# An audio-tower layer on eight cores: another interleaving of the two token halves and the weight pieces

### What does this kernel compute?

```python
h = tok(x)                                  # convolutions, two layer norms, feed-forward, max over 3 tokens
h = h + attn(layernorm(h))                  # linear attention with decay, 8 heads, running state over tokens
h = h + ffn(layernorm(h))                   # the experts below
def ffn(flat):                              # flat is normalised once more
    out = swiglu(flat @ shared_in_w.T) @ shared_out_w.T + shared_out_b
    comb, cnt = top2_of_4_experts_in_the_better_of_2_groups(flat)
    h_expert = swiglu(flat @ expert_in_w.T)
    routed = cnt @ expert_out_bias
    for e in range(8):
        routed = routed + comb[:, e:e + 1] * (h_expert @ expert_out_weight[e].T)
    return out + routed
```

### What was edited?

The four strings are exchanged; no instruction is added or taken away, and each half keeps the order of its own steps.

```diff
 ORDERS = dict(
-    PE="00w101010011010011010010001001001010001001101010100111001101000011111101110101111",
-    ACT="00101010011110001010001000101000100001110011011000101101010010111011111001101111",
-    DVE="00w11001w10w1w000w11w01w0w01000011w0010001w000w01100101011100111100101001111101100101111011",
-    POOL="0101001001100w1101000100w00101w100ww00w101001w100w10001111010110100111011011010110101111",
+    PE="00w101010011010010110010001001001010001000111101010101010101000010111011011111111",
+    ACT="00101011001011000110000110000101110010000110100101001110010010110010111110111111",
+    DVE="010w0101w0ww1w00w0111001w010100w001w01010100w000100110w111011011000110001001011010111111111",
+    POOL="010101110000110w0101w010w0101www01010100w00w11111100010010010011000110101001001010110111111",
 )
```

More of the change, by code:

```diff
@@ L95 @@
 ORDERS = dict(
-    PE="00w101010011010011010010001001001010001001101010100111001101000011111101110101111",
-    ACT="00101010011110001010001000101000100001110011011000101101010010111011111001101111",
-    DVE="00w11001w10w1w000w11w01w0w01000011w0010001w000w01100101011100111100101001111101100101111011",
-    POOL="0101001001100w1101000100w00101w100ww00w101001w100w10001111010110100111011011010110101111",
+    PE="00w101010011010010110010001001001010001000111101010101010101000010111011011111111",
+    ACT="00101011001011000110000110000101110010000110100101001110010010110010111110111111",
+    DVE="010w0101w0ww1w00w0111001w010100w001w01010100w000100110w111011011000110001001011010111111111",
+    POOL="010101110000110w0101w010w0101www01010100w00w11111100010010011000110101001001010110111111",
 )
```

### What did one profiled run look like?

The page is one execution under the profiler, slowest core; times in us unless marked ns, Lnnn a source line. Parts: engine busy times, 40 slices in busy tenths (PEclk is TensorE's granted clock), DMA queues, the critical chain, the costliest instruction groups (busy, mean ns, idle before and its releaser), DMA issues.

```text
span 96.7 us, 1766 instructions; the slowest of 8 cores (95.9 to 96.7 us)
## 1 busy us (share of the span) xinstructions
PE 90.3 (93%) x617; PEld 69.6 (72%) x617; DVE 59.4 (61%) x189; ACT 49.9 (52%) x153; POOL 35.0 (36%) x63
## 2 busy tenths in 40 slices
PE   6999998999999999999887999999999999999950
PEld 4464786878988575498534598999789789888740
DVE  4601052774999868785499579885734957283281
ACT  5034697556869601931258467356662699044400
POOL 4700303622327934115100042143304395609950
PEclk9999999999999999999999999999999999999997
DMA  2989920000000000000000000000000000000021
GB/s 31 251 231 293 310 112 7 0 0 0 0 3 3 7 0 0 0 0 0 0 0 0 7 0 0 0 7 0 0 3 0 0 3 27 0 27 7 0 73 32
DMA packets 1750, 3.47 MB, mean 36 GB/s; under 512 B 333, under 2 KB 1483, under 8 KB 1613
## 3 DMA queue, kind: packets, MB, share of 16 engines
q1 hardware_dynamic: 1597, 3.31, 12.6%
q10 hardware_dynamic: 144, 0.04, 0.2%
HBM read 2.97 MB, written 0.38 MB: 35 GB/s over the span
## 4 chain that ended last, share of the span: by engine, by line
PE 78%; DVE 10%; ACT 7%; issue 1%; POOL 1%; DVEq 0%
PE PS L390 7%; PE PS L571 6%; PE PS L715 6%; PE PS L717 5%; PE PS L716 5%; PE PS L666 4%; PE PS L404 3%; PE PS L671 3%; PE PS L592 3%; PE PS L667 3%; PE PS L685 3%; PE PS L427 3%; PE PS L611 2%; ACT squares L738 2%; PE PS L416 2%; PE PS L448 2%
## 5 line engine op out<-in xcount | busy, mean ns | idle before, releaser
L390 PE MATMUL PS<-busy 128*128 128x256 f32 x75 | 13.6, 307 | 0.0
L390 PEld LDWEIGHTS PS<-busy 128*128 128x128 f32 x75 | 10.4, 193 | 2.6 <-issue 2.2
L335 POOL TENSOR_TENSOR rstd<-var,weights 128x3 f32<-128x3 f32 x6 | 5.4, 898 | 18.8 <-ACT squares L738 18.8
L326 POOL TENSOR_TENSOR w_lo<-split_staged,w_hi 128x384 fp32r<-128x384 f32 x8 | 8.1, 1032 | 6.5 <-DVE w_hi L953 6.5
L715 PE MATMUL PS<-w_hi,h_hi 128*128 128x512 f32 (+1 forms) x26 | 10.0, 386 | 0.0
L717 PE MATMUL PS<-w_hi,h_lo 128*128 128x512 f32 (+1 forms) x26 | 9.8, 377 | 0.0
L716 PE MATMUL PS<-w_lo,h_hi 128*128 128x512 f32 (+1 forms) x26 | 9.7, 374 | 0.0
L883 ACT ACTIVATE scores<-PS,comb 128x128 f32<-128x128 f32 x20 | 5.7, 369 | 6.2 <-PE PS L717 6.2
L571 PE MATMUL PS<-q_own,k 64*128 64x512 f32 x24 | 7.8, 639 | 1.2 <-DVE scores L1035 1.0
L1035 DVE TENSOR_TENSOR scores<-PS,weights 128x512 f32<-128x512 f32 x12 | 7.7, 684 | 0.3 <-PE PS L571 0.2
L1177 DVE SCALAR_TENSOR_TENSOR held<-PS,comb,held 128x128 f32<-128x128 f32 x12 | 4.2, 346 | 5.8 <-PE PS L717 5.7
(11 more groups left out here) (211 smaller groups left out, 222.7 us busy)
## 6 DMA issues: line engine op xcount, KB each, us to landing
split_staged<-wsplit SPq DMA_DIRECT2D x1, 1536.0 KB, 10.0
weights<-wpack SPq DMA_DIRECT2D x1, 705.0 KB, 7.7
out<-held SPq DMA_DIRECT2D x4, 64.0 KB
weights<-wpack SPq DMA_DIRECT2D x1, 225.0 KB, 3.1
x<-x_cm SPq DMA_DIRECT2D x1, 192.5 KB, 2.9
x<-x_cm SPq DMA_DIRECT2D x1, 183.5 KB, 4.8
out<-held SPq DMA_DIRECT2D x1, 63.0 KB
out<-held SPq DMA_DIRECT2D x1, 55.0 KB
```

What stands on the lines that cost most here:

```text
L326: TT(w_lo[:, cols], staged[:, cols], w_hi[:, cols].bitcast(F32), ALU.subtract).then_inc(w_low, 1)
L335: TT(rstd[c][:, :], var[c][:, :], w("halfneg"), ALU.pow).then_inc(s["rstd_ready"], 1)
L390: mm(PS[:, CB * c + FREE_BANK[name], 0:BUSY], busy[:, 0:D], busy[:, :], start=True, stop=True)
```

### What were the times without the change?

| | |
|---|---|
| time, median of 2 runs (98.23 to 98.43) | 98.33 us |
| the profiled execution's own time | 98.52 us |
| its span on the slowest core | 96.7 us |
| TensorE busy | 90.3 us (93%) |
| VectorE busy | 59.4 us (61%) |
| ScalarE busy | 49.9 us (52%) |
| GpSimd busy | 35.0 us (36%) |
| share of the chain that ended last: PE, DVE, ACT | 78%, 10%, 7% |
| granted TensorE clock, mean of the slowest core | 0.993 |

### Faster or slower?

The edit cost 4.3% of the run time.

| | before | after |
|---|---|---|
| time, median | 98.55 us | 102.91 us |
| ratio after to before, 95% interval | | 1.0427 (1.0368 to 1.0486) |
| span of the profiled execution, slowest core | 96.7 us | 101.2 us |
| spans of the eight cores | 95.9 to 96.7 us | 96.5 to 101.2 us |
| TensorE busy on the slowest core | 90.3 us | 94.1 us |

The account below looks back on a forecast made before the run. The prediction took TensorE, busy 93% of the span, to bound the kernel. Its terms, -0.6 (copies) - 0.6 (middle) + 0.3 (end) = -0.9 us, gave 97.4 us, range 95.6 to 98.9 us.

Parts of the forecast that it names:

- Masked q copies: Half 0's masked q copies on VectorE, slowed while GpSimd formed low weight pieces: at best 1.1 us won, 0.6 us counted.
- The worry that two weight pieces would still collide with them: w1 and w2 still start just ahead of the q copies, so 0.6 us was counted instead of 1.1 us.
- The middle: Between 36 and 60 us, TensorE's waits of 0.76 and 0.55 us: finer interleaving may save half of 1.3 us, 0.6 us.
- The two stretches that the prediction cited: 36 to 50 us and 50 to 60 us, where TensorE was said to lose 0.76 us and 0.55 us.
- The end: Half 1's six expert steps, now alone, nearly even between matmuls and emptying banks: 0.3 us of waits added.
- The strongest way to the other side: Copies collide as before, lone expert steps wait 0.3 us at five steps, no middle gain: 99.8 us, under 2% slower.
- Its next sum: That case with another 0.5 us lost: 100.4 us; slower by over 2% was given a chance of 0.06.

### Why was the prediction wrong?

The main cause of the measured outcome: half 1's cum step, behind which half 1's first masked scores stand in VectorE's order, had stood behind half 0's attention output (its at step) on VectorE and ScalarE and was moved ahead of half 0's t0 on both. This turned TensorE's two waits of 0.48 and 0.55 us for half 1's masked scores into one of 1.59 us. Behind it the granted clock fell from its upper to its lower level, 2.4 to 1.2 GHz, on seven of eight cores of the profiled execution, for up to 13.6 us, and the slowest core's span grew from 96.7 to 101.2 us. With this step alone moved, the kernel of before took 103.16 us in place of 98.55; with this step alone put back, the changed kernel took 98.14 us in place of 102.91; with its orders as they are and twelve filler matmuls in the wait, 98.35 us.

Point by point:

- **Masked q copies, forecast 0.6 us won, at best 1.1: right in the copies, too large in what they are worth.** The prediction took the time by which VectorE's copies ran too long as time that TensorE lost. The copies did become short: VectorE's shortest, median and longest took 407, 415 and 646 ns, where before the change the longest took 1,156, and on core 0 half 0's two took 0.97 us in place of 2.02. The worry that two weight pieces would still collide with them was nearly needless: on core 0 they ran from 28.19 to 30.17 us and the copies began at 29.74, so they met for 0.4 us. After the change, VectorE's copies on core 0:

```profile
L1013 DVE TENSOR_SCALAR q_own<-q,weights x4: 407/415/646, 29.7 to 39.4; 128x384 f32<-128x384 f32 x4
```

  But TensorE had its fillers and the small matmuls of L554 and L559 to do meanwhile, and had waited only 0.19 us for the copies. Core 0 before, then after:

```profile
31.58 0.37 PE L559 MATMUL PS<-logl,weights 128*128 128x16 f32 x2
32.14 1.13 PE L571 MATMUL PS<-q_own,k 64*128 64x512 f32 x4 [0.19 <-DVE q_own L1013]
```

```profile
31.25 0.37 PE L559 MATMUL PS<-logl,weights 128*128 128x16 f32 x2
31.55 1.13 PE L571 MATMUL PS<-q_own,k 64*128 64x512 f32 x4
```

  From the start of L559 to the first scores it is 0.56 us before and 0.30 after, so 0.26 us was won, and 0.23 to 0.26 on every core.

  The Trainium skill, page "SBUF — State Buffer", section "SBUF: two separate sides", says that GpSimd and a VectorE instruction that runs in a 2-port mode or has two SBUF inputs share a pair of ports as an exclusive lock, so that the later one stands still. No row names the mode of these copies. The trace before the change agrees for VectorE in what it lost: beside four weight pieces that GpSimd ran back to back in 4.13 us, two copies took 2.02 us, and mostly clear of such pieces 0.97 us.

- **The middle, forecast 0.6 us won: this is the step that failed.** It took the 0.76 and 0.55 us that TensorE waited between 36 and 60 us as time that a finer interleaving could only shorten, by half, and put most of it down to half 0's residual on VectorE. Only the 0.55 us ahead of half 1's s2 stood behind the residual; 0.48 us, ahead of its s1, stood behind half 1's cum step, and 0.29 us was a wait for ScalarE. The masks of s1, for which s2 waits, stay behind the residual after the change, and it is made no sooner. What came sooner was the work ahead of the wait, so the waits grew from 1.32 to 1.88 us, and s2 started 4.58 us after half 0's output projection in both kernels. No wait was shortened: with the cum step put back and the rest of the new orders kept, the waits were 0.28, 0.48 and 0.55 us as before. And a wait was priced at its own length. Its real price was the clock: core 0, where it fell for longest, took 4.7 us more than core 5, which ran the same program at a mean clock of 0.995.

- **The clock stood in no term.** The two stretches that the prediction cited showed a granted clock of 1.00, and every term was worked out at that level. Nothing asked whether TensorE's idle time there could cost the level itself, in a kernel whose fillers do no other work than to keep TensorE busy. The Trainium skill, page "TensorE: Matmul & The Clock Gate", section "What's actually happening", has a gate with two settings, set by how busy TensorE has been of late, and checks that run free of the kernel's start. The trace agrees with the two settings: 1.00 and 0.50 where a stretch lies wholly on one side. It fits the free-running checks too, without proving them: equal waits of 1.59 us were followed by 13.6 us at the low clock on core 0, some 3 us on core 1, and none on core 5.

- **The end, forecast 0.3 us lost, as half 1's expert steps, now alone, wait for their banks.** Near: on core 5, at full clock, its expert steps e0 to e4 took 91.02 - 83.72 = 7.30 us, where five steps of 1.38 us are 6.90, so 0.4 us went beyond the matmuls. Before the change, on core 5 too, the seven steps that ended there took 90.39 - 80.58 = 9.81 us, against 9.66. The loss is about 0.25 us.

- **The strongest way to the other side, 99.8 us.** It was built from collisions and bank waits, and so lacked the one mechanism that mattered. The range ended at 98.9 us, below this case itself. (Its next sum is off by a little: 0.5 us more gives 100.3 us, not 100.4.)

Without the fall of the clock the direction would have been right and the size too large: the same orders with the cum step put back were 0.36% faster than before, 0.35 us, where 0.9 us had been forecast. The time would then have lain within the range, but partly by luck: the middle's waits stayed as they were, the copies gave less than half of their term, and these two with the loss at the end come to about nothing. Where the other 0.3 us came from was not looked into.

### What carries over to other kernels?

On a TensorE-bound kernel, price a wait twice: by how much it delays what stands behind it, and by what a granted clock of 0.50 behind it would cost; here 0.56 us more of waiting delayed nothing by itself and cost over 4 us through the clock. An engine's time on the chain is not yet what can be won there: look how long TensorE itself waited, here 0.19 us for copies that ran 1.1 us too long. Before reordering the engines that feed TensorE, look for the wait whose end doesn't move; making the work ahead of it earlier only lengthens it. A few fillers in such a wait cost nothing and can hold the clock (here six were enough). The spans and clocks of all cores are to be looked at first, as a single core can hide the loss (core 5 took 96.5 us).

### What did the runs show of the hardware that was not expected?

- A wait of 1.59 us, the same on all eight cores to 0.01 us, was followed by 13.6 us at half clock on one core, by some 10 us on four, by some 3 us on two and by none on one. Which cores lost most changed from execution to execution; the time of the kernel is that of its slowest core, so it was slow in each of 11 executions (102.39 to 103.54 us).
- A single filler (recorded as 0.38 us) in the middle of the wait, which cut it into 0.82 and 0.37 us, did not hold the clock; six at its start, which left 0.68 us, did.
- The clock stayed at 0.50 on core 0 from 52 to 64 us, while TensorE was busy for the whole of those 12 us.
